# Reordering W1's chunks in the second half and keeping a second chunk of W2 in DRAM

### What does this kernel compute?

```python
# x (512, 512, 64), W1 (64, 128, 512), W2 (64, 512, 128), all float32; EPS = 1e-5
h = einsum('bdc,cid->bci', x, W1) + b1
h = (h - m1) * (g1 * rsqrt(v1 + EPS)) + be1
h = relu(h)
y = einsum('bci,cdi->bcd', h, W2) + b2
y = (y - m2) * (g2 * rsqrt(v2 + EPS)) + be2
out = sigmoid(transpose(y, (0, 2, 1)))          # (512, 512, 64)
```

### Which lines change?

In the second half the squeeze phase walks W1 in the order 1, 2, 3, 0 (counted from 0), so that its first three chunks are loaded from `kept_w` and the one prepared chunk is the last. W2's chunk 1 joins the kept ones: its four pieces are stored in the first half, two over each tile of the expand chunk that uses it, and loaded in the second. The deferred store of the first half's last output tile moves from the second tile of the second half's first chunk to the first tile of its second chunk. The diff, cut to its core:

```diff
-    LEAD = (LOT, RAW * LOT)
+    LEAD = (LOT, 0)
-    KEPT = [(0, 1), (0, 2), (0, 3), (1, 0)]
+    KEPT = [(0, 1), (0, 2), (0, 3), (1, 0), (1, 1)]
...
+        def slice_of(half, phase, j):
+
+            return (j + 1) % CHUNKS if half > 0 and phase == 0 else j
+
         def is_loaded(half, phase, j):
 
-            return half > 0 and (phase, j) in KEPT
+            return half > 0 and (phase, slice_of(half, phase, j)) in KEPT
+
+        def kept_number(half, phase, j):
+            return KEPT.index((phase, slice_of(half, phase, j)))
...
-            if half == 0 and phase == 0 and j > 0 and q >= RAW:
+            if phase == 0 and j > 0 and q >= RAW:
                 return RAW + MORE + q - RAW
...
-                             x[row:row + P, bass.ds(j * P + p * n, n), :]).then_inc(x_loaded[t], 16)
+                             x[row:row + P, bass.ds(slice_of(half, 0, j) * P + p * n, n), :]).then_inc(x_loaded[t], 16)
...
+                if half > 0 and home >= RAW + MORE:
+                    for p in range(PIECES):
+                        sp.wait_ge(last_stored[p], 16 * half)
...
-                for k in range(2, CHUNKS):
-                    load_lots(half, 1, k, 0, LOTS)
+                if is_loaded(half, 1, 1):
+                    load_lots(half, 1, 2, 0, RAW + MORE)
+                    for p in range(PIECES):
+                        load_kept(1, 1, p)
+                    load_lots(half, 1, 2, RAW + MORE, LOTS)
+                else:
+                    load_lots(half, 1, 2, 0, LOTS)
+                load_lots(half, 1, 3, 0, LOTS)
...
+                        if t == 0 and is_loaded(half + 1, 0, 0):
+                            for p in range(PIECES):
+                                load_kept(0, 0, p)
...
-                        scale2(half, k, q)
+                        if not is_loaded(half, 1, k):
+                            scale2(half, k, q)
...
                     def next_of_phase2(g):
-                        prep(half, 1, k + 1, g, prep_bank)
+                        if not is_loaded(half, 1, k + 1):
+                            prep(half, 1, k + 1, g, prep_bank)
...
             def output_chunk(half, k, between):
-                output_tile(half, k, 0, nothing)
+                def keep_second(g):
+                    if (half, k) == (0, 1) and g in (SPAN - 1, 3 * SPAN - 1):
+                        store_kept(1, 1, g // (2 * SPAN))
+                output_tile(half, k, 0, keep_second)
                 store(half, k, 0, 0)
 
                 def between_and_store(g):
                     between(g)
+                    if (half, k) == (0, 1) and g in (1, SPAN + 1):
+                        store_kept(1, 1, 2 + g // SPAN)
...
                         store_kept_early(half, j, g)
+                        if half > 0 and j == 1 and g % SPAN == 1:
+
+                            store(half - 1, LAST_J, LAST_T, g // SPAN)
...
-                        if first and half > 0 and g >= GROUPS - 2 * PIECES and g % 2 == 1:
-
-                            store(half - 1, LAST_J, LAST_T, (g - LAST_G) // 2 + PIECES - 1)
...
                 def next_of_phase2(g):
-                    act.wait_ge(group_made, products(half, 1, k, LAST_T, g))
-                    copy_prep(half, 1, k + 1, g, prep_bank)
+                    if not is_loaded(half, 1, k + 1):
+                        act.wait_ge(group_made, products(half, 1, k, LAST_T, g))
+                        copy_prep(half, 1, k + 1, g, prep_bank)
```

More of the change, by code:

```diff
@@ L203, in piece, with kept_piece @@
             return slice(p * SPAN * BANK, (p + 1) * SPAN * BANK)
-        def kept_piece(phase, j, p):
-            n = KEPT.index((phase, j)) * C * P + p * SPAN * BANK
+        def kept_piece(number, p):
+            n = number * C * P + p * SPAN * BANK
             return kept_w[:, n:n + SPAN * BANK]
@@ L252, in load_lot @@
                     sp.wait_ge(prep_made, items(*before[:3], LOT * before[3] + LOT - 1))
-                if RAW <= home < RAW + MORE and (j - 1) * LOTS + q < RAW + MORE:
+                if RAW <= home < RAW + MORE and (before is None or before[:2] != (half, phase)):
                     if raw[home] is turned2:
@@ L259, in load_lot @@
                 c = slice(q * LOT * GC, (q + 1) * LOT * GC)
+                if half > 0 and home >= RAW + MORE:
+                    for p in range(PIECES):
+                        sp.wait_ge(last_stored[p], 16 * half)
                 if phase == 0:
-                    sp.dma_start(raw[home][:, :, :], W1[c, :, bass.ts(j, P)].rearrange("c i d -> i c d")
+                    sp.dma_start(raw[home][:, :, :], W1[c, :, bass.ts(slice_of(half, 0, j), P)].rearrange("c i d -> i c d")
                                  ).then_inc(raw_loaded[home], 16)
@@ L295, in load_kept @@
             def load_kept(phase, j, p):
-                n = KEPT.index((phase, j))
+                n = kept_number(1, phase, j)
                 sp.wait_ge(kept_stored[p], 16 * (n + 1))
-                _, phase_before, j_before = before_chunk(1, phase, j)
-                sp.wait_ge(group_made, products(1, phase_before, j_before, LAST_T, (p + 1) * SPAN - 1))
-                sp.dma_start(wt[:, piece(p)], kept_piece(phase, j, p)).then_inc(kept_loaded[p], 16)
+                sp.wait_ge(group_made, products(*before_chunk(1, phase, j), LAST_T, (p + 1) * SPAN - 1))
+                sp.dma_start(wt[:, piece(p)], kept_piece(n, p)).then_inc(kept_loaded[p], 16)
             def load_rows(half, pair):
@@ L457, in weights_ready @@
                 elif g % SPAN == 0:
-                    pe.wait_ge(kept_loaded[g // SPAN], 16 * (KEPT.index((phase, j)) + 1))
+                    pe.wait_ge(kept_loaded[g // SPAN], 16 * (kept_number(half, phase, j) + 1))
             def squeeze_tile(half, j, t, turn_next, between):
@@ L510, in rest_of_first @@
                 def rest_of_first(g):
-                    if LEAD[half] <= g + AHEAD < GROUPS:
+                    if LEAD[half] <= g + AHEAD < GROUPS and not is_loaded(half, 0, 0):
                         prep(half, 0, 0, g + AHEAD, prep_bank)
@@ L587, in store_kept @@
                 act.wait_ge(prep_copied, items(0, phase, j, (p + 1) * SPAN - 1))
-                act.dma_start(kept_piece(phase, j, p), wt[:, piece(p)]).then_inc(kept_stored[p], 16)
+                act.dma_start(kept_piece(KEPT.index((phase, j)), p), wt[:, piece(p)]).then_inc(kept_stored[p], 16)
             def store_kept_early(half, j, g):
@@ L854, in _ @@
                         first = LEAD[half] // LOT + g // LOT
-                        if t == 0 and g % LOT == 0 and first < LOTS:
+                        if t == 0 and g % LOT == 0 and first < LOTS and not is_loaded(half, 0, 0):
                             scale1(half, 0, first)
```

### What did one profiled run look like?

How to read it: one execution, slowest core, us unless ns; L and a number is a source line. 1 busy time by engine, 2 the same in 40 slices (tenths; PEclk the granted TensorE clock), 3 DMA queues, 4 the chain that set the end, 5 groups by cost and what they waited for, 6 DMA issues and landing times.

```text
span 707.2 us, 14794 instructions
## 1 busy us (share of the span) xinstructions
PE 667.3 (94%) x5892; PEld 661.2 (93%) x5892; DVE 492.8 (70%) x828; ACT 412.5 (58%) x612; POOL 412.3 (58%) x322
## 2 busy tenths in 40 slices
PE   2989999999998999999999999899999999999992
PEld 1979999999998999999998999899999999999992
DVE  2559967576474789898966655455558889898972
ACT  1546546546676766666665544344467666667662
POOL 1758787788798527270605688688888716271200
PEclk9999999999999999999999999999999999999997
DMA  9899998999948859898999889868884749898587
GB/s 318 250 292 352 325 343 318 367 345 314 359 154 293 269 211 387 339 393 312 350 394 373 330 312 413 344 222 333 291 349 156 239 167 386 336 393 320 225 335 296
DMA packets 98084, 221.08 MB, mean 313 GB/s; under 512 B 5664, under 2 KB 77024, under 8 KB 77536
## 3 DMA queue, kind: packets, MB, share of 16 engines
q1 hardware_dynamic: 86256, 136.14, 55.8%
q10 hardware_dynamic: 11760, 83.99, 29.6%
HBM read 136.09 MB, written 84.02 MB: 311 GB/s over the span
## 4 chain that ended last, share of the span: by engine, by line
PE 78%; DMA 11%; DVE 3%; POOL 2%; ACT 1%; SPq 1%; issue 1%; ACTq 0%; POOLq 0%
PE bank L486 28%; PE bank L472 26%; PE bank L434 13%; PE bank L450 11%; DMA raw<-L_rec_W 5%; DMA slot<-r_x 4%; DVE raw L746 2%; DMA out<-slot 2%; POOL packed L382 1%; DVE h L737 1%; POOL raw L370 1%; SPq L246 1%; ACT h L604 0%; ACT wt L583 0%; POOL packed_third L382 0%
## 5 line engine op out<-in xcount | busy, mean ns | idle before, releaser
L472 PE MATMUL bank<-turned,wt 128*128 128x128 f32 x2048 | 274.8, 278 | 3.1 <-ACT turned L567 2.4
L472 PEld LDWEIGHTS bank<-turned,wt 128*128 128x128 f32 x2048 | 252.1, 194 | 5.3 <-ACT turned L567 4.3
L382 POOL COPY packed<-slot 128x512 f32<-128x512 f32 x168 | 196.7, 1175 | 90.8 <-PE bank L434 46.1
L486 PE MATMUL bank<-wt,h 128*128 128x128 f32 x2048 | 246.0, 275 | 0.0
L486 PEld LDWEIGHTS bank<-wt,h 128*128 128x128 f32 x2048 | 237.0, 192 | 0.0
L567 ACT ACTIVATE turned<-bank 128x512 f32<-128x512 f32 x256 | 152.2, 595 | 117.2 <-PE bank L434 117.0
L737 DVE TENSOR_TENSOR h<-bank,h 128x512 f32<-128x512 f32 x192 | 132.1, 691 | 112.8 <-PE bank L472 112.8
L583 ACT ACTIVATE wt<-bank 128x512 f32<-128x512 f32 x192 | 113.6, 596 | 106.6 <-PE bank L450 99.3
L790 DVE TENSOR_TENSOR slot<-bank,spread 128x512 f32<-128x512 f32 x224 | 153.7, 690 | 28.2 <-PE bank L486 25.8
L610 ACT ACTIVATE slot<-slot 128x1024 f32<-128x1024 f32 x112 | 115.3, 1052 | 42.0 <-DVE slot L790 41.4
L370 POOL TENSOR_TENSOR raw<-raw,s2t 128x1024 f32<-128x1024 f32 x40 | 75.4, 1901 | 79.0 <-DMA raw<-L_rec_W 79.0
(11 more groups left out here) (57 smaller groups left out, 203.2 us busy)
## 6 DMA issues: line engine op xcount, KB each, us to landing
slot<-r_x SPq DMA_DIRECT2D x64, 1024.0 KB, 10.2
out<-slot ACTq DMA_DIRECT2D x56, 1024.0 KB, 7.8
raw<-L_rec_W SPq DMA_DIRECT2D x80, 256.0 KB, 6.7
kept_w<-wt ACTq DMA_DIRECT2D x16, 1024.0 KB, 5.9
wt<-kept_w SPq DMA_DIRECT2D x16, 1024.0 KB, 4.8
raw<-L_rec_W SPq DMA_DIRECT2D x28, 512.0 KB, 10.0
out<-spread ACTq DMA_DIRECT2D x8, 1024.0 KB, 7.5
spread<-L_rec_W SPq DMA_DIRECT2D x12, 512.0 KB, 12.0
```

What stands on the lines that cost most here:

```text
L382: nc.gpsimd.tensor_copy(packed_of(half, j, t, g)[:, :, :], x_tile(half, t)[:, :, g * GC:(g + 1) * GC].rearrange("p d c -> p c d")).then_in ...
L472: mm = nc.tensor.matmul(mm_bank[g % MM_BANKS][:, c * P:(c + 1) * P], wt_c[:, g * GC + c, :], turned[g % 2][:, c, :], start=True, stop=True)
L486: mm = nc.tensor.matmul(mm_bank[g % MM_BANKS][:, c * P:(c + 1) * P], h[:, g * GC + c, t * P:(t + 1) * P], wt_c[:, g * GC + c, :], start=Tr ...
```

### What were the times without the change?

| | before |
|---|---|
| median of 3 runs | 702.93 us (701.14 to 705.29) |
| profiled execution | 708.95 us, span 707.2 us |
| TensorE matmul busy | 667.3 us (94%), 5892 instructions |
| VectorE busy | 492.8 us (70%) |
| ScalarE, GpSimd busy | 412.5 us, 412.3 us (58% each) |
| DMA | 221.08 MB, mean 313 GB/s |

### What did the forecast say?

The prediction took TensorE to set the pace where the change acts, with VectorE slower in the tile without transposes. It summed 702.9 - 7.1 + 5.5 - 2.5 + 1.5 = 700.3 us, range 695.5 to 706.0.

### What happened to the run time?

Change in run time: +2.8%.

The changed kernel takes 723.62 us (721.41 to 725.59, 6 runs) against 703.42 us of the kernel before (701.14 to 705.29, 6 runs): ratio 1.0282, 95% interval 1.0254 to 1.031. The time lies far above the predicted range.

A forecast was written before the change was run, and what follows sets the result against it.

The forecast's parts named there:

- the transposes: Second half, W2's second chunk no longer prepared: 16 x 0.44 = 7.1 us of TensorE's work removed.
- the tile where VectorE is slower: Expand tile losing its transposes: VectorE's sixteen pairs need 21.3 us, so 5.5 us come back as a TensorE wait.
- the moved store: At 442 to 456 us, first half's last output stores crowding x loads move later: 2.5 us of 3.9 us back.
- the extra store and the change of halves: 4.2 MB more stores in the first half's expand phase, and a change of halves 3.6 us shorter: +1.5 us.
- the order neutral: W1's chunk of transposes in the second half only moves to that half's third chunk: no change in the sum.
- The contrary case: Extra stores and denser change-of-halves traffic delay output slots and x tiles by 11 us: about 709.8 us; slower 0.24.

### Why was the prediction wrong?

The prediction was 700.3 us, a small gain; the kernel took 723.6, 20 us more than before.

**The main cause.** The kernel has stretches in which the DMA is full (404 to 428 GB/s in the windows in which TensorE stood), and the change puts 4.2 MB transfers into them just ahead of loads or stores that TensorE is about to need. Three such placements account for the loss, each taken back by itself. The store of W2's second chunk in the first half costs 8.7 us (without it 714.3 us, ratio 1.0158 in place of 1.0282). The move of the deferred output store into the second squeeze chunk costs 7.3 us (back in its old place 715.9 us, ratio 1.0179). The first quarter of weights that the new order loads at the change of halves costs 5.4 us (without its load 720.5 us, ratio 1.0205). By the intervals each of these estimates has 3 to 4 us to either side. Together they are 21.4 us against 20.2 measured; the 1.2 us of gain that this leaves for all the rest cannot be told from the 2.8 us (7.1 less 4.3) worked out below, nor from none. No run takes all three back at once.

**Right: the transposes.** The prediction had 64 transposes, 7.1 us, removed; the trace has 5828 instructions in place of 5892.

**Right in mechanism, a little too large: the tile where VectorE is slower.** The prediction held that most of these 7.1 us would come back as a wait for VectorE in the expand tile that loses its transposes, 5.5 us. VectorE ran the pairs of addition and shuffle at 1.24 us each, not 1.33 (in the chain, the addition at 592.85 us and the one thirteen pairs on at 609.02), sixteen of them in 19.9 us in place of 21.3, and TensorE lost 40 instructions there, 4.3 us. The pitch of 1.33 us read before had been that of TensorE's groups with their transposes.

```profile
592.85 0.47 DVE slot L816
593.33 0.72 DVE spread L797
594.04 0.51 DVE slot L816
...
609.02 0.58 DVE slot L816
```

**Wrong in sign: the moved store.** The prediction expected 2.5 us back at the stall in the second squeeze chunk, since the deferred output store would leave the x loads alone. It reasoned from where the store had been, and did not lay out what the new place holds: the x tile for that chunk's second tile is asked for at 431 us, and the stores begin at 432.8 us. Its last quarter took 22.98 us from issue to landing in place of 16.10, TensorE's wait grew from 2.0 to 6.3 us, and with the granted clock at 0.76 in that window 8.5 us of work were missing, where 3.8 had been. With the store in its old place and the rest of the change kept, the load took 15.60 us. What loads (q1) and stores (q10) moved from 433 to 456 us, in the changed kernel and with the store in its old place:

```profile
q1 hardware_dynamic: 745, 5.45, 59.9%
q10 hardware_dynamic: 529, 3.94, 40.6%
...
q1 hardware_dynamic: 1083, 7.84, 81.0%
q10 hardware_dynamic: 264, 1.89, 19.9%
```

So the move cost 7.3 us where 2.5 us of gain were expected. The Trainium skill, "DMA: Bandwidth & Descriptors", section "Queues, rings and completion order", says that each DMA engine takes turns between the queues that have work. The trace of the changed kernel agrees at the change of halves: from 369 to 388 us, with loads on one queue and stores on the other, the two moved 576 and 512 packets, 4.19 and 3.80 MB.

```profile
q1 hardware_dynamic: 576, 4.19, 53.3%
q10 hardware_dynamic: 512, 3.80, 47.5%
```

**Mis-sized: the extra store and the change of halves, +1.5 us for both.** They measured 8.7 us and 5.4 us. The store of 4.2 MB was taken as 11 us of transfer partly filling idle gaps. But it went into one chunk of 35 us that already moves 8.4 MB of outputs and 4.2 MB of raw weights: 16.8 MB at the 420 GB/s seen are 40 us, by this estimate. From 275 to 310 us the kernel before moved 12.74 MB and the changed one 14.51, which is as good as full:

```profile
DMA packets 5617, 12.74 MB, mean 364 GB/s; under 512 B 393, under 2 KB 4589, under 8 KB 4589
...
DMA packets 3899, 14.51 MB, mean 414 GB/s; under 512 B 313, under 2 KB 2390, under 8 KB 2390
```

The pieces of the store took 7.9 to 13.5 us to land (median 10.6, against 5.9 us for all kept stores before). ScalarE stood 2.95 us until the first of them, 12.87 us under way, had landed and it could overwrite that piece, and the transposes, the next raw loads and the products waited behind it; 89 instructions or 9.6 us were missing there. The raw lot asked for at 292.22 us took 16.85 us. From 292 to 309 us the loads, here raw weights in packets of about 1 KB, moved far less than the stores, whose packets are of about 7 KB:

```profile
q10 hardware_dynamic: 742, 5.37, 75.3%
q1 hardware_dynamic: 1688, 1.63, 27.3%
```

How much of this came from the size of the packets, and how much from raw loads that had not been asked for yet, no run separates.

**Missed: what the first product of the second half needs.** The prediction called the order neutral, because the transposes only move. But they had also been making weights: before, half of the first chunk's weights already lay in SBUF at the change of halves, prepared from lots loaded in good time. Now the first quarter can be loaded only when the last tile has left it, and sits behind the x tile in a full queue: 17.0 us to land, at 386.9 us. TensorE stood from 378.9 us, but for eight transposes of x, to 386.98 us. Two nearer explanations, the x tile alone and the order of ScalarE's work, were tried and fell: adding 32 transposes there took the wait for x away and left the time at 723.9 us (ratio 1.0274), and moving ScalarE's copy gave 726.7 us (ratio 1.0293). Only leaving out the quarter's load made the first product follow its x (382.77 us) and shortened the time, to 720.5 us. With both, no load of the quarter and the 32 transposes, no wait over 0.9 us was left there and the kernel took 719.3 us (ratio 1.0195), so x was a second bound close behind.

**The contrary case** in the prediction named the right mechanism, extra stores and dense traffic delaying slots and x tiles, but priced it once, at the 11 us of transfer (709.8 us). It struck at three places, one of which, the second squeeze chunk, this case did not name, and in each of them a window of 10 us had a lower granted clock as well (0.83, 0.68 and 0.76).

### What carries over to other kernels?

Where the DMA is full for a stretch, price a transfer by what stands behind it there, not by its mean share of the span: lay out, stage by stage, the bytes due before the next tile is needed and the time to move them. A store moved off one load's path lands on another's; list which loads are issued in the new place. Before calling moved work neutral, ask which data it left ready in memory when the next stage began, and where a wait has several conditions, check the landing time of each transfer and not only the engine that the profile names.

### What did the runs show of the hardware?

A stop of TensorE costs more than its length. In the changed kernel TensorE stood 3.16 us, made eight transposes in 1.44 us and stood 3.51 us more; the mean granted clock of that window (380 to 390 us) was 0.68, and the eight instructions of the first product took 2.04 us. Without the load of the first quarter it stood 2.67 us and made the same eight transposes, and the first product began right behind them at 382.77 us: the clock stayed at 1.00 and the eight instructions took 1.16 us. Full speed and half speed are its two levels, 2.4 and 1.2 GHz, so 0.68 is a mean over both. The Trainium skill, "TensorE: Matmul & The Clock Gate", section "What's actually happening", says that throttled is the default and that activity releases it; the two windows agree with that, as the clock was low where the stops were longer. The length of one stop does not settle it: at the stall in the second squeeze chunk a stop of 2.0 us in the kernel before went with 0.94 and 0.89 (440 to 460 us), and one of 2.1 us, with the deferred store in its old place, with 1.00.

Sixteen DMA engines with loads and stores at once moved 420 to 430 GB/s over 10 us, on this one core, and no window of 10 us in any of these traces has more; the windows of the changed kernel in which TensorE stood have 404 to 428.
